# A mixture-of-experts stage on eight cores: the late closing and the router's search begin five tiles earlier

## The chip, the cores and the metric

The program runs on the 8 cores of one Trainium2 chip. Each core computes half a sequence's final result and nothing is exchanged between cores; the time is that of the slowest core, in device microseconds (us). Each core has five engines with queues of their own: PE (TensorE, matrix products; its weight loads are a row of their own, PEld), DVE (VectorE), ACT (ScalarE), POOL (GpSimd) and SP (SyncE). They wait for each other by semaphores alone. An engine works its instructions off in order, so a wait holds up all that stands behind it.

## The reference, cut to what matters

Two transformer layers with modulated layer norms. The stage that is changed is the first layer's feed-forward part:

```
x = x + ga * _L0_attn_ref(h, ...)
h = _layernorm(x, axis=-1) * (1 + cb) + sb
logits = jnp.einsum('bld,ed->ble', h, gate_weight)
kth_val = jnp.sort(logits.reshape(-1))[expert_k - 1]
gates = logits * (logits >= kth_val)
h1 = jax.nn.gelu(jnp.einsum('bld,ehd->bleh', h, w1) + b1, approximate=True)
y = jnp.einsum('bleh,edh->blde', h1, w2) + b2.T[None, None]
x = x + gb * jnp.einsum('blde,ble->bld', y, gates)
```

There are 4 sequences of 1024 tokens with 128 channels, and 8 experts of 512 hidden rows. The threshold `kth_val` is one value over the logits of all 4 sequences, so every core works out all of them and applies the experts to its own sequence only.

## The kernel before

The kernel lays channels across the 128 partitions and splits tokens into chunks of 512. Attention of layer 0 runs until 982 us of the span; the function `experts(..., layer=0)` follows, until 1106 us, and after it come a layer norm (`ln3`), the projection, attention and experts of layer 1.

In `experts` a *unit* is one expert on one chunk, and a *tile* is a quarter of a unit's 512 hidden rows. With 2 chunks and 8 experts there are 16 units and 64 tiles. Per tile t, PE runs `up(t + 4)` (three half-precision passes of 128x512, L1517 to L1519) and `down(t)` (three passes, L1530, L1531, L1534). Between them ACT computes the gelu (L1606) and a half-precision copy (L1598, `split`), POOL subtracts that copy from the gelu to get the low half (L1631), and DVE takes a unit's finished sum out of its bank after its fourth tile (the *eviction*, L1643).

Three further things are woven into the tiles by numbers:

- The *late closing*: the last pair of heads of the last sequence is closed inside this stage. After the tile `OUT_TILE` (5) PE runs `last_out`, after `MEAN_TILE` (7) `late_mean` and after `LATE_TILE` (10) `late_tokens`: 16 small products, 8 of squares for the variance (L1506) and 8 of centred values for the logits (L1507), two and two in turn, into one bank (`number`). DVE feeds them (L1668, L1674, L1681), ACT makes the squares in its iteration `MEAN_TILE + AHEAD + 1` (L1614; `AHEAD` is 4). ACT then takes the square root in its iteration `LATE_TILE + AHEAD + 1` (L1618, L1619), which needs a table load before and one after it, since the gelu uses another table. DVE waits for it (`late_logits`, L1688) and finishes the logits.
- The *search* for the threshold: 16 rounds of two bits, round k after tile `ROUND_FIRST + (ROUND_GAP * k) // 2`, that is tiles 16, 18, ... 46. In a round DVE counts three times over all logits (L1349), PE sums the counts across partitions (L1567, waiting for `r.counted`), and DVE turns the sum into the next bits (L1359 to L1361) and the next bounds (L1346). Between count and close DVE calls `evict_before(t)`, which takes out every unit that is complete by tile t.
- The *gates*: `GATES_AT` (49, 50). After tile 49 PE transposes the gates, and from tile 50 on it spreads one unit's gate over the partitions per tile (L1544) as long as `GATED[spread] <= t // HT - 1`, that is unit m from tile 4m + 4 on. DVE multiplies the unit by it (the *weighing*, L1734), adds it to the chunk's sum (L1749), and updates `xT` after a chunk's last unit (L1755). What is left after tile 63 follows behind the loop.

At its end PE runs 14 matmuls without use for the result (`WARM_EXPERTS`, L1583), which keep its clock up; they wait for nothing but the last gelu. The block of the next stage begins when the engines have left this one.

## Time and profile before

| | us |
|---|---|
| median of 3 runs (1332.3 to 1333.55) | 1332.87 |
| the profiled execution, time of the run | 1330.58 |
| its span on the slowest core (core 5) | 1328.8 |
| spans of cores 0 to 7 | 1320.8, 1325.9, 1322.0, 1327.5, 1318.5, 1328.8, 1319.2, 1321.9 |
| busy in the span: PE, DVE, POOL, ACT | 1224.0 (92%), 943.9 (71%), 801.4 (60%), 723.3 (54%) |

The span is from the first to the last instruction of a core, and the run's time is 1.8 us longer. Busy shares are averages over many stages with different limits; inside one stage the timeline of an engine and the releaser behind a gap tell who waits for whom. PEclk is the share of TensorE's full clock (2.4 GHz) that was granted.

### The profile page before, as it was taken

Reading aid. Unit: us, or ns where it says so; the run is one execution under the profiler, and the core shown is the slowest. Engines: PE = TensorE matmul, PEld = TensorE weight load, DVE = VectorE, ACT = ScalarE, POOL = GpSimd, SP = SyncE. Lnnn points to the kernel's source line nnn. Section 1 sums busy time; section 2 is a strip of 40 time slices with the busy share of each in tenths; the row PEclk is TensorE's granted clock in tenths of the full one; section 3 lists DMA queues with packets and bytes.
Section 4 is the critical chain, followed back from the end, with each engine's and each line's share of the span. In section 5 each row is a group of like instructions: output and inputs, shape, how many; then the busy total and the mean of one; then the engine's idle time right before and its main releaser. Section 6 shows DMA issues by size and latency. Waiting matters only on the chain. (4 is left out here: it accounts for less than half of the span.)

```text
span 1328.8 us, 25519 instructions; the slowest of 8 cores (1318.5 to 1328.8 us)
## 1 busy us (share of the span) xinstructions
PE 1224.0 (92%) x9809; PEld 520.2 (39%) x9809; DVE 943.9 (71%) x2216; ACT 723.3 (54%) x963; POOL 801.4 (60%) x576
## 2 busy tenths in 40 slices
PE   1499999999999999999999999999999998888897
PEld 1244444444444444444444444444434434111243
DVE  2767777777777767777767777777824888778245
ACT  1255655556655555555455545465557762267686
POOL 1446567775577666566665566665576770995066
PEclk9989999999999999999999999999999998579999
DMA  7000000000000000000000000000000001220000
GB/s 233 25 2 17 9 10 9 10 16 10 9 10 9 9 9 1 2 1 2 1 2 1 2 1 2 1 1 1 1 1 1 1 1 72 64 64 17 1 1 9
DMA packets 11372, 21.20 MB, mean 16 GB/s; under 512 B 1116, under 2 KB 5468, under 8 KB 10996
## 3 DMA queue, kind: packets, MB, share of 16 engines
q1 hardware_dynamic: 7092, 17.47, 4.2%
q10 hardware_dynamic: 4160, 2.10, 0.6%
q8 instruction: 79, 1.29, 0.4%
q14 instruction: 41, 0.34, 0.1%
HBM read 19.30 MB, written 0.26 MB: 15 GB/s over the span
## 5 line engine op out<-in xcount | busy, mean ns | idle before, releaser
L1127 POOL TENSOR_TENSOR total<-total,probs 128x1024 f32<-128x1024 f32 (+2 forms) x320 | 547.6, 1711 | 336.6 <-PE o L867 316.8
L989 ACT ACTIVATE probs<-pair_banks 128x1024 f32<-128x1024 f32 (+2 forms) x320 | 240.1, 769 | 301.2 <-PE pair_banks L857 161.1
L1194 DVE CUSTOM_DVE_ANT_0 masked<-pair_banks,consts_sb 128x384 bf16<-128x384 f32 (+3 forms) x512 | 222.7, 486 | 31.9 <-PE pair_banks L896 28.4
L867 PE MATMUL o<-probs,values 128*64 128x512 f32 (+3 forms) x1280 | 242.4, 482 | 0.5 <-ACT probs L989 0.5
L1197 DVE TENSOR_REDUCE maxima<-pair_banks 128x2 f32<-128x1024 f32 x128 | 156.8, 1225 | 20.8 <-PE pair_banks L896 16.2
L1631 POOL TENSOR_TENSOR hidden_low<-active,hidden_high 128x512 f16<-128x512 f32 x100 | 116.6, 1175 | 48.7 <-ACT hidden_high L1598 43.7
L896 PE MATMUL pair_banks<-k_high,q_high 64*128 64x512 f16 (+3 forms) x768 | 128.2, 331 | 7.3 <-DVE maxima L1194 2.7
L841 PE MATMUL pair_banks<-q_high,k_high 64*128 64x512 f16 (+3 forms) x768 | 126.9, 327 | 4.1 <-ACT probs L989 3.5
L843 PE MATMUL pair_banks<-q_high,k_low 64*128 64x512 f16 (+3 forms) x768 | 125.2, 323 | 0.0
L857 PE MATMUL pair_banks<-shift,shift_rows 64*128 64x512 f16 (+3 forms) x768 | 125.1, 323 | 0.0
L845 PE MATMUL pair_banks<-q_low,k_high 64*128 64x512 f16 (+3 forms) x768 | 125.1, 323 | 0.0
L867 PEld LDWEIGHTS o<-probs,values 128*64 128x64 f32 x1280 | 69.6, 135 | 103.0 <-issue 100.9
L2136 DVE TENSOR_REDUCE quad_maxima<-small 128x1 f32<-128x512 f32 x128 | 79.1, 681 | 20.2 <-PE small L1989 19.7
L1284 DVE SCALAR_TENSOR_TENSOR xT<-pair_banks,mod,xT 128x1024 f32<-128x1024 f32 x31 | 39.8, 1284 | 75.3 <-PE pair_banks L948 75.3
L1606 ACT ACTIVATE active<-hidden,cols 128x512 f32<-128x512 f32 x100 | 68.9, 690 | 34.2 <-PE hidden L1519 30.0
L896 PEld LDWEIGHTS pair_banks<-k_high,q_high 64*128 64x128 f16 x768 | 37.1, 93 | 112.5 <-issue 44.0
L989 ACT ACTIVATE total<-pair_banks 128x1024 f32<-128x1024 f32 x64 | 62.0, 1021 | 28.7 <-PE pair_banks L857 28.7
L841 PEld LDWEIGHTS pair_banks<-q_high,k_high 64*128 64x128 f16 x768 | 37.3, 94 | 99.9 <-DVEq L1186 31.5
L1182 DVE SCALAR_TENSOR_TENSOR q_low<-pair_banks,bqk,q_high 128x1024 f16<-128x1024 f32 x32 | 41.1, 1284 | 47.0 <-ACT q_high L1001 47.0
L2083 ACT ACTIVATE probs<-scores 128x1024 f32<-128x1024 f32 x64 | 61.5, 1022 | 14.7 <-PE scores L2009 13.7
L1218 DVE RECIPROCAL compact<-sums_turned 32x16 f32<-32x16 f32 x248 | 60.7, 245 | 3.9
L948 PE MATMUL pair_banks<-normed,w_out 128*128 128x512 f32 x124 | 60.7, 612 | 3.0 <-ACT values L1038 3.0
(341 smaller groups left out, 2462.7 us busy)
## 6 DMA issues: line engine op xcount, KB each, us to landing
w_raw<-in_w SPq DMA_DIRECT2D x16, 256.0 KB, 2.6
mlp_raw<-in_up SPq DMA_DIRECT2D x9, 256.0 KB, 2.7
mlp_raw<-in_down SPq DMA_DIRECT2D x9, 256.0 KB, 2.7
xT<-in_xT SPq DMA_DIRECT2D x1, 2048.0 KB, 21.5
tokens<-in_L_attn_x ACTq DMA_DIRECT2D x3, 512.0 KB, 27.8
w_qkv_raw<-in_w_qkv SPq DMA_DIRECT2D x3, 512.0 KB, 16.1
rope_sb<-in_rope SPq DMA_DIRECT2D x1, 1536.0 KB, 8.3
wmod<-in_wmod SPq DMA_DIRECT2D x1, 768.0 KB, 10.6
```

The lines of the kernel that those rows point to most:

```text
L841: pe.matmul(out[:, s, 0:n], k_high[par][rows, keys], q_high[par][rows, here], start=True, stop=False)
L843: pe.matmul(out[:, s, 0:n], k_low[par][rows, keys], q_high[par][rows, here], start=False, stop=False)
L845: pe.matmul(out[:, s, 0:n], k_high[par][rows, keys], q_low[par][rows, here], start=False, stop=False)
L857: pe.matmul(out[:, s, 0:n], chip.shift_rows[rows, :], shift[par][rows, here], start=False, stop=True).then_inc(score_ready, 1)
L867: pe.matmul(o_psum[DH0 * s:DH0 * (s + 1), c, q0 - c * CHUNK:q0 - c * CHUNK + n], v[i % 2][:, j, s, :], probs_of(i, u)[:, s, :], start=(j = ...
L896: first, ins = (pe.matmul(out[:, s, 0:n], q_high[par][rows, k * P:(k + 1) * P], k_high[par][rows, c * CHUNK:c * CHUNK + n], start=True, st ...
L989: nc.scalar.activation(probs_of(i, u), src[:, :, 0:unit(u)[3]], ACT.Exp, scale=SCALE).then_inc(probs_ready, 1)
L1127: nc.gpsimd.tensor_tensor(acc, acc, probs_of(i, u), ALU.add).then_inc(added, 1)
L1194: nc.vector.tensor_tensor_reduce(masked[turn.bank][:, s, 0:n], src[:, s, 0:n], const(chip, "mask_strip")[:, CHUNK - n:], 1.0, LOWEST, ALU. ...
L1197: nc.vector.tensor_reduce(maxima[:, :, c, k:k + 1].rearrange("p s k -> p (s k)"), src[:], AX_X, ALU.max).then_inc(free, 1)
L1631: nc.gpsimd.tensor_tensor(low[t % RING][:], active[t % RING][:], high[t % RING][:], ALU.subtract).then_inc(low_ready, 1)
L2136: nc.vector.tensor_reduce(maxima[g % 2][:, j, k, c:c + 1], small[bank][:], AX_X, ALU.max).then_inc(small_free[bank], 1)
```

## The change

All numbers of the weave move: `OUT_TILE`, `MEAN_TILE`, `LATE_TILE` from 5, 7, 10 to 4, 6, 8; the search from tiles 16 to 46 to tiles 11 to 41; the gates from (49, 50) to (44, 45). Three smaller edits go with them. `late_tokens` runs its 8 variance products first, into a bank of their own (`gate[0]`), and counts `late_done` once after them and once after the 8 products of the logits. ACT's square roots move from iteration 15 to iteration 12, and the one over the early tokens goes ahead of the wait. DVE copies the shifts (L1688 before) before it waits for the roots. No instruction is added or removed.

```diff
--- before.py
+++ after.py
@@ -576,11 +576,11 @@
                 nc.vector.tensor_tensor(chunk(chip.h_low, u), h32[u][:], chunk(chip.h_high, u), ALU.subtract)
 
 
-ROUND_FIRST, ROUND_GAP = 16, 4
-GATES_AT = ((49, 50), (12, 14))
-
-
-OUT_TILE, MEAN_TILE, LATE_TILE = 5, 7, 10
+ROUND_FIRST, ROUND_GAP = 11, 4
+GATES_AT = ((44, 45), (12, 14))
+
+
+OUT_TILE, MEAN_TILE, LATE_TILE = 4, 6, 8
 
 
 UNITS = [(0, 0), (0, 1), (1, 1), (4, 1), (2, 1), (1, 0),
@@ -1454,7 +1454,7 @@
             deviation, token_inverse = late("deviation", [P, NTILE]), late("token_inverse", [P, NTILE])
             logit_shift, scaled = late("logit_shift", [P, BATCH, EXPERTS]), late("scaled", [P, NTILE, EXPERTS])
             EARLY = NTILE - OWN_TILES
-            token_var, at = number[:, CHUNK // 4:CHUNK // 4 + OWN_TILES], CHUNK // 2
+            token_var, at = gate[0][:, 0:OWN_TILES], CHUNK // 2
             raw = number[:, at:at + (OWN_TILES + BATCH) * EXPERTS].rearrange("p (t e) -> p t e", e=EXPERTS)
 
             def late_chunk(c):
@@ -1499,13 +1499,12 @@
             def late_tokens():
 
                 pe.wait_ge(late_squares, 2)
-                for c in range(2):
-                    for i in range(CHUNK // P):
-                        at = slice(i * P, (i + 1) * P)
-                        tile = c * (CHUNK // P) + i
-                        pe.matmul(token_var[:, tile:tile + 1], square[c][:, at], chip.mean_ones[:, 0:1], start=True, stop=True)
-                        ins = pe.matmul(raw[:, tile, :], centred[c][:, at], chip.gate_scaled[:, LATE_BATCH, :], start=True, stop=True)
-                ins.then_inc(late_done, 1)
+                for weighted, to, by in ((square, lambda k: token_var[:, k:k + 1], chip.mean_ones[:, 0:1]),
+                                         (centred, lambda k: raw[:, k, :], chip.gate_scaled[:, LATE_BATCH, :])):
+                    for k in range(OWN_TILES):
+                        c, i = divmod(k, CHUNK // P)
+                        ins = pe.matmul(to(k), weighted[c][:, i * P:(i + 1) * P], by, start=True, stop=True)
+                    ins.then_inc(late_done, 1)
 
             def up(t):
                 n, k = t // (HT * UNIT_EXPERTS), t % (HT * UNIT_EXPERTS)
@@ -1612,12 +1611,12 @@
 
                         act.wait_ge(late_centred, c + 1)
                         nc.scalar.square(square[c][:], centred[c][:]).then_inc(late_squares, 1)
-                if layer == 0 and t == LATE_TILE + AHEAD + 1:
+                if layer == 0 and t == LATE_TILE + AHEAD:
+
+                    nc.scalar.activation(deviation[:, 0:EARLY], chip.token_squares[:], ACT.Sqrt, bias=chip.eps[:, 0:1], scale=1.0 / CH)
 
                     act.wait_ge(late_done, 4)
-                    nc.scalar.activation(deviation[:, EARLY:], token_var, ACT.Sqrt, bias=chip.eps[:, 0:1])
-                    nc.scalar.activation(deviation[:, 0:EARLY], chip.token_squares[:], ACT.Sqrt, bias=chip.eps[:, 0:1], scale=1.0 / CH)\
-                        .then_inc(deviation_ready, 1)
+                    nc.scalar.activation(deviation[:, EARLY:], token_var, ACT.Sqrt, bias=chip.eps[:, 0:1]).then_inc(deviation_ready, 1)
             split(TILES - 1)
 
         @block.gpsimd
@@ -1682,10 +1681,10 @@
 
             def late_logits():
 
-                dve.wait_ge(late_done, 4)
+                dve.wait_ge(late_done, 5)
+                link(nc.vector.tensor_copy(logit_shift[:], raw[:, OWN_TILES:, :]))
 
                 dve.wait_ge(deviation_ready, 1)
-                link(nc.vector.tensor_copy(logit_shift[:], raw[:, OWN_TILES:, :]))
                 link(nc.vector.reciprocal(token_inverse[:], deviation[:]))
                 for raw_logits, at, n in ((chip.raw_logits[:], 0, EARLY), (raw[:, 0:OWN_TILES, :], EARLY, OWN_TILES)):
                     here = slice(at, at + n)
```

PE, around `late_tokens`. Before, the end of tile 10 and the first six of 16 products that alternate:

```order
L1531 MATMUL y_0<-hidden_high_2,w12T 128x512
L1534 MATMUL y_0<-hidden_low_2,w12T 128x512
L1506 MATMUL number<-mean_ones,late_square 128x1
L1507 MATMUL number<-gate_scaled,late_centred 128x8
L1506 MATMUL number<-mean_ones,late_square 128x1
L1507 MATMUL number<-gate_scaled,late_centred 128x8
L1506 MATMUL number<-mean_ones,late_square 128x1
L1507 MATMUL number<-gate_scaled,late_centred 128x8
```

After, the end of tile 8, the products and the start of tile 9:

```order
L1529 MATMUL y_0<-hidden_high_0,w12T 128x512
L1530 MATMUL y_0<-hidden_high_0,w12T 128x512
L1533 MATMUL y_0<-hidden_low_0,w12T 128x512
L1506 MATMUL gate_0<-mean_ones,late_square 128x1 x8
L1506 MATMUL number<-gate_scaled,late_centred 128x8 x8
L1516 MATMUL hidden_1<-h_high,w12T 128x512
L1517 MATMUL hidden_1<-h_high,w12T 128x512
```

The products stand two tiles earlier, while `late_mean` stands one tile earlier, so two tiles instead of three lie between them.

DVE, first count and close of the search (y0_0 and y0_1 are the banks of finished units, number0 the bank with the summed counts). Before:

```order
L1349 TENSOR_SCALAR router0_below,router0_count<-logits0,router0_bound 128x256 x3
L1643 TENSOR_SCALAR y_sb0<-y0_0,cols 128x512
L1643 TENSOR_SCALAR y_sb0<-y0_1,cols 128x512
L1359 TENSOR_SCALAR router0_passed,router0_steps<-number0 128x3
L1360 CAST router0_digit<-router0_steps 128x1
L1361 SCALAR_TENSOR_TENSOR router0_key<-router0_digit,router0_key 128x1
L1332 TENSOR_SCALAR router0_flip<-router0_key 128x1
L1333 TENSOR_SCALAR router0_flip<-router0_flip 128x1
L1346 TENSOR_SCALAR router0_bound<-trial_bits_sb,router0_key,router0_flip 128x3
```

After:

```order
L1349 TENSOR_SCALAR router0_below,router0_count<-logits0,router0_bound 128x256 x3
L1642 TENSOR_SCALAR y_sb0<-y0_0,cols 128x512
L1359 TENSOR_SCALAR router0_passed,router0_steps<-number0 128x3
L1360 CAST router0_digit<-router0_steps 128x1
L1361 SCALAR_TENSOR_TENSOR router0_key<-router0_digit,router0_key 128x1
L1332 TENSOR_SCALAR router0_flip<-router0_key 128x1
L1333 TENSOR_SCALAR router0_flip<-router0_flip 128x1
L1346 TENSOR_SCALAR router0_bound<-trial_bits_sb,router0_key,router0_flip 128x3
```

The first round has one eviction in place of two. That of a round at tile 4m + 3 now takes out unit m, whose last product stands directly ahead of the round's sum on PE; before, it stood a tile ahead.

DVE, the end of the stage (gate0_0 and gate0_1 are the banks of spread gates). Before:

```order
L1734 TENSOR_TENSOR y_sb0<-y_sb0,gate0_1 128x512
L1749 TENSOR_TENSOR y_sb0<-y_sb0 128x512
L1734 TENSOR_TENSOR y_sb0<-y_sb0,gate0_0 128x512
L1749 TENSOR_TENSOR y_sb0<-y_sb0 128x512
L1734 TENSOR_TENSOR y_sb0<-y_sb0,gate0_1 128x512
L1749 TENSOR_TENSOR y_sb0<-y_sb0 128x512
L1643 TENSOR_SCALAR y_sb0<-y0_1,cols 128x512
L1734 TENSOR_TENSOR y_sb0<-y_sb0,gate0_0 128x512
L1749 TENSOR_TENSOR y_sb0<-y_sb0 128x512
L1734 TENSOR_TENSOR y_sb0<-y_sb0,gate0_1 128x512
L1749 TENSOR_TENSOR y_sb0<-y_sb0 128x512 x2
L1755 SCALAR_TENSOR_TENSOR xT<-y_sb0,mod,xT 128x512
```

After:

```order
L1733 TENSOR_TENSOR y_sb0<-y_sb0,gate0_0 128x512
L1748 TENSOR_TENSOR y_sb0<-y_sb0 128x512
L1733 TENSOR_TENSOR y_sb0<-y_sb0,gate0_1 128x512
L1748 TENSOR_TENSOR y_sb0<-y_sb0 128x512
L1642 TENSOR_SCALAR y_sb0<-y0_0,cols 128x512
L1733 TENSOR_TENSOR y_sb0<-y_sb0,gate0_0 128x512
L1748 TENSOR_TENSOR y_sb0<-y_sb0 128x512
L1642 TENSOR_SCALAR y_sb0<-y0_1,cols 128x512
L1733 TENSOR_TENSOR y_sb0<-y_sb0,gate0_1 128x512
L1748 TENSOR_TENSOR y_sb0<-y_sb0 128x512 x2
L1754 SCALAR_TENSOR_TENSOR xT<-y_sb0,mod,xT 128x512
```

Behind the last eviction stood two weighings (units 14 and 15), three additions and the update of `xT`; now one weighing (unit 15), two additions and the update stand there. Between the last two evictions stood four weighings; now one stands there.

## Rows read from the trace of the kernel before

**Rows 1.** Core 5 by stretch: length; PE, PEld, DVE, ACT, POOL busy (count); PEclk; DMA; GB/s.
```profile
984.70:1021.50 36.80, 36.80 (x171) 18.30 (x172) 14.26 (x37) 27.86 (x46) 20.94 (x18) 0.91 0.01 1
1012.70:1016.10 3.40, 3.40 (x10) 1.16 (x9) 0.07 (x1) 3.10 (x6) 1.15 (x1) 0.50 0.00 0
1098.50:1106.20 7.70, 5.97 (x17) 1.95 (x17) 7.51 (x13) 0.00 (x0) 0.00 (x0) 0.78 0.00 0
1165.00:1178.00 13.00, 12.06 (x58) 1.55 (x50) 7.63 (x13) 6.40 (x7) 12.25 (x10) 0.50 0.22 61
```

**Rows 2.** The last of these stretches on core 4.
```profile
1165.00:1178.00 13.00, 11.16 (x72) 2.38 (x73) 11.02 (x21) 10.90 (x13) 12.25 (x10) 1.00 0.22 62
```

**Rows 3.** Timeline of PE: start us, length us, what [idle before, releaser].
```profile
1008.53 0.28 PE L1506 MATMUL number<-mean_ones,late_square 128*128 128x1 f32 x2
...
1012.02 0.38 PE L1517 MATMUL hidden<-h_high,w12T 128*128 128x512 f16 x1
...
1017.59 0.38 PE L1517 MATMUL hidden<-h_high,w12T 128*128 128x512 f16 x1
...
1018.88 0.38 PE L1517 MATMUL hidden<-h_high,w12T 128*128 128x512 f16 x1
...
1021.47 0.17 PE L1567 MATMUL number<-router_count,ones 128*128 128x3 f32 x1
...
1034.85 0.39 PE L1567 MATMUL number<-router_count,ones 128*128 128x3 f32 x2
...
1038.39 0.39 PE L1567 MATMUL number<-router_count,ones 128*128 128x3 f32 x2 [0.55 <-DVE router_below L1349]
...
1041.43 0.38 PE L1567 MATMUL number<-router_count,ones 128*128 128x3 f32 x2
```

**Rows 4.** Timeline of ACT: the late squares.
```profile
1006.65 1.15 ACT L1614 ACTIVATE late_square<-late_centred 128x512 f32<-128x512 f32 x2
```

**Rows 5.** Timeline of DVE: statistics, first counts, one search round.
```profile
1016.03 0.19 DVE L1688 COPY late_logit_shift<-number 128x32 f32<-128x32 f32 x1 [9.24 <-ACT late_deviation L1619]
...
1019.37 0.48 DVE L1349 TENSOR_SCALAR_CACHE_REDUCE router_below<-logits,router_bound 128x256 bf16<-128x256 f32 x1
...
1034.71 0.75 DVE L1643 TENSOR_SCALAR y_sb<-y,cols 128x512 f32<-128x512 f32 x1
...
1035.75 0.94 DVE L1361 SCALAR_TENSOR_TENSOR router_key<-router_digit,router_key 128x1 int32<-128x1 int32 x1
```

**Rows 6.** Timeline of POOL in that search round.
```profile
1034.22 2.45 POOL L1631 TENSOR_TENSOR hidden_low<-active,hidden_high 128x512 f16<-128x512 f32 x2 [1.09 <-ACT hidden_high L1598]
```

**Rows 7.** Timeline of PE: first spread, last product, warming matmuls.
```profile
1077.49 0.38 PE L1544 MATMUL gate<-gates_b,gate_sel 24*128 24x512 bf16 x1
...
1098.12 0.38 PE L1534 MATMUL y<-hidden_low,w12T 128*128 128x512 f16 x1
...
1101.27 4.88 PE L1583 MATMUL hidden<-h_high,w12T 128*128 128x512 f16 x14
```

**Rows 8.** Timeline of DVE in the closing.
```profile
1085.07 0.67 DVE L1734 TENSOR_TENSOR y_sb<-y_sb,gate 128x512 f32<-128x512 f32 x1
...
1085.66 1.20 DVE L1749 TENSOR_TENSOR y_sb<-y_sb 128x512 f32<-128x512 f32 x1
...
1086.79 0.68 DVE L1734 TENSOR_TENSOR y_sb<-y_sb,gate 128x512 f32<-128x512 f32 x1
...
1088.50 0.74 DVE L1643 TENSOR_SCALAR y_sb<-y,cols 128x512 f32<-128x512 f32 x1
...
1091.94 0.67 DVE L1734 TENSOR_TENSOR y_sb<-y_sb,gate 128x512 f32<-128x512 f32 x1
...
1095.37 0.67 DVE L1734 TENSOR_TENSOR y_sb<-y_sb,gate 128x512 f32<-128x512 f32 x1
...
1098.43 0.68 DVE L1749 TENSOR_TENSOR y_sb<-y_sb 128x512 f32<-128x512 f32 x1
...
1105.39 0.75 DVE L1755 SCALAR_TENSOR_TENSOR xT<-y_sb,mod,xT 128x512 f32<-128x512 f32 x1
```


## The prediction

> **What bounds the kernel now.** I looked at the spans of the cores first: nothing passes between them, so the slowest, core 5 with 1328.8 us, sets the time, and a gain must come on every core. Next came busy time by stretch, to see which engine limits the changed stage where. From the stage's first matmul to the first round of the search, 984.7 to 1021.5 us, PE is busy for all 36.80 us, and for 3.4 us of them at half its clock (0.50 of 2.4 GHz, so 1.2 GHz) right behind the small products of `late_tokens` [rows 1]. There PE is the bound. In the closing, 1098.5 to 1106.2 us, PE is mostly busy with warming matmuls and DVE is busy for 7.51 of 7.70 us: DVE is the bound [rows 1].
>
> Then the timelines, engine by engine. A tile costs PE 1.29 us (1017.59 to 1018.88), and a pair of rounds, four tiles, takes 1034.85 to 1041.43 = 6.58 us. Four tiles alone are 5.18; the rest is the two sums and PE waiting for DVE's counts, once per pair by 0.55 us or more [rows 3]. So the search is a loop through DVE and PE. In the closing PE starts its last product of tile 63 at 1098.12 and ends it 0.38 later, at 1098.50 [rows 7]; DVE ends at 1105.39 + 0.75 = 1106.14 [rows 8]. The stage has a tail of 7.64 us in which DVE alone still weighs and adds. This tail is what can be won.
>
> **The change part by part.** I split the stage at two marks: PE's sum of the first round (1021.47 [rows 3]) and PE's first spread (1077.49 [rows 7]). Between the marks the same 16 rounds and 34 tile steps stand before and after, so what counts is when the first mark comes and how long the closing behind the second takes.
>
> *Before the first mark.* Five tiles fewer stand ahead of it: 5 x 1.295 = 6.5 us earlier. `last_out` and `late_mean` both move by one tile, as does everything DVE does for them, so they meet as before. The products move by two tiles, but their squares only by one: the squares end at 1006.65 + 1.15 = 1007.80 [rows 4] and would end near 1006.50; PE reaches the products at 1008.53 [rows 3] and would reach them at 1008.53 - 2.59 = 1005.94. The slack of 0.73 becomes a wait of 0.56, with the semaphore 0.6 us. Queued behind it on PE are tiles 9 to 11 and the first sum, so it is on the path.
>
> Is DVE ready for a sum that comes so early? The products take 1008.53 to 1012.02 = 3.49 us [rows 3], so the logits' products end at 1006.54 + 3.49 = 1010.03. From the copy of the shifts to the last count DVE needs 1016.03 to 1019.37 + 0.48, 3.8 us [rows 5]. That gives 1014.1 with a semaphore, against 1021.47 - 6.5 + 0.6 = 1015.6 on PE: 1.5 us of slack, no wait. This cover rests on two things. One is ACT: today DVE waits 9.24 us for the roots [rows 5], which come only after the gelu of tile 15, whose matmuls stand behind the products. In iteration 12 no gelu behind the products is ahead of them; their table load runs beside the products, and they need only the first half of these, so I let them come before 1010.03. The other is the slow clock behind the products. Without it PE would come 3.4 / 2 = 1.7 us earlier, wait 0.2 for DVE, and the sum would gain 1.5. The two table loads hold up ACT's gelus of tiles 13 and 14 while PE is in the products and delivers no new tile to ACT; PE did not wait for them before either, as it is busy throughout [rows 1].
>
> *Between the marks.* Evictions and rounds change places. A round at tile 4m + 3 takes out a unit whose last product has just ended, where it used to be a tile old. In the settled loop PE's sum waits for the counts and the product is over by then, so the eviction (start 1034.71 [rows 5], while the sum starts at 1034.85 [rows 3]) slips by 0.1 to 0.2 us. Behind it L1361 lasts 0.94 us for one element per partition, and ends with POOL's pair, at 1034.22 + 2.45 = 1036.67 [rows 5, 6]; without POOL it would take about the 0.16 of its kind, so 0.78 us of a slip is swallowed there. In the first round PE is late instead, and the eviction delays the close by 0 (hidden by the same wait, or made good by the one eviction less) to 0.55 us. I take 0.1, near the lower end, as the next wait is at hand. Sum between the marks: 0.1, bounds -0.5 and 0.7.
>
> *The closing.* Before: 1106.14 - 1077.49 = 28.65 us. After, 19 tiles instead of 14 stand behind the gates, and 15 spreads instead of 14 fall into the loop. A weighing and an addition take DVE 0.60 + 1.13 = 1.72 us beside POOL (1085.07 to 1086.79), and 0.60 + 0.60 when POOL is done (an addition is 1.20 long at 1085.66 and 0.68 at 1098.43) [rows 8]. PE's tile with a spread takes the same 1.72. Evictions are absorbed: 1088.50 to 1091.94 holds one and is twice 1.72 [rows 8]. So spread 13 (tile 58) comes 13 x 1.72 = 22.4 us after the first. DVE is behind by then: the update of `xT` after chunk 0 stretches one step to 1091.94 to 1095.37 = 3.43, 1.7 us too long; the first unit of chunk 1 has no addition and gives 1.1 back; the lag from spread to weighing, 0.7 to 0.8 before the update, is 1.4 for unit 10 and 2.1 after the eviction at tile 56. Weighing 13 starts at 24.5. From there only DVE's own work counts: weighing 13 and addition 12 (1.2), eviction 14, weighing and addition (1.9), eviction 15, weighing (1.3), two additions (1.5), update (0.75): 6.6 us, end at 31.1, take 31.0. PE ends tile 63 at 22.4 + 0.3 + 1.3 + 4 x 0.65 + 0.6 = 27.2, a little before DVE wants eviction 15 (27.5). The warming matmuls follow the last spread from 27.6 on and take 14 x 0.215 + 0.2 = 3.2 us at the full clock: 30.8, just under DVE. The closing is 2.35 us longer, while 5 tiles less stand ahead: the tail shrinks from 7.64 to about 3.8 us.
>
> *Sum:* -6.5 + 0.6 + 0.1 + 2.35 = -3.45 us, rounded to -3.4. On the profiled execution 1328.8 becomes 1325.4, the run 1330.58 becomes 1327.2. That run lies 2.3 us under the median of 1332.87; from the median I get **1329.5**. Bounds of the terms: waits 0.3 to 1.0, between the marks -0.5 to 0.7, closing 1.4 to 3.4, together -5.3 to -1.4.
>
> Three to four additions (units 9 to 11, perhaps 12) come to lie beside POOL, each 0.53 us longer; that is in the 2.35. The Trainium skill (SBUF — State Buffer, "SBUF: two separate sides") says that a DVE operation with two SBUF inputs and a GpSimd operation that reads SBUF exclude each other for a whole instruction. It speaks against this change. By that rule each of four such additions could lose up to a whole POOL operation. The trace agrees that an addition ends with POOL's operation, but it never loses more than 0.53 to 0.8.
>
> **The rivals.**
>
> A. *PE's clock takes the place of DVE.* Before, the closing had a slow stretch too (0.78 over the tail), and the 14 warming matmuls took 4.88 us [rows 1, 7], unseen since DVE ended with them. If the last stretch ran at 1.2 GHz, they would take 14 x 0.43 = 6.0 us and end at 33.6: 2.6 us given back, gain 0.8. For it: PE has only 3.8 us left there. Against: the slow stretch before followed three spreads with gaps, which go. The same family: 0.6 us of waiting now stands ahead of 3.5 us of small products, and the slow stretch behind them could be twice as long; 1.7 us given back, gain 1.7. The Trainium skill (TensorE: Matmul & The Clock Gate, "What's actually happening") says that the slow clock is the default state and activity lifts it. That is this rival's rule; the half speed behind the products agrees with it. Chance 0.16, no change that can be measured.
>
> B. *DVE falls further behind in the closing* (the additions meet POOL at worse moments, 0.5 us each over four, and PE's spreads then wait): 2 us given back, gain 1.4. Chance 0.09, no change.
>
> C. *Slower: the search loop slips by one POOL operation.* If the eviction, which now waits for the product ahead of the sum, delays L1361 by more than the 0.78 us it has, the wait reaches the next POOL operation, 2.45 / 2 = 1.23 us on [rows 6]. That would come in each of 8 rounds: 9.8 us lost against 3.4 gained, 6.4 slower, 1339.3. Against: the slip is 0.1 to 0.2. Chance 0.05.
>
> D. *The slow cores of layer 1.* From 1165 to 1178 core 5 runs at 0.50 while core 4 runs at 1.00 [rows 1, 2]. If the shift ends this on all slow cores, 13 / 2 = 6.5 us more are won (1323); if it holds on for longer, 6.5 are lost and 3.1 remain slower (1336). Nothing in the change touches it. Chance 0.03 and 0.03.
>
> **How the numbers follow.** The forecast has 0.64, and time 1328 to 1330.2. A and B lie at 1331.2 to 1332.1, C at 1339.3, D at 1323 and 1336. About 0.2%, 2.7 us, is what a measurement of this kernel can tell from no change, so faster means below 1330.2. Of the forecast's 0.64 some 0.04 fall short of it. Faster: 0.60 + 0.03 = 0.63; the same: 0.16 + 0.09 + 0.04 = 0.29; slower: 0.05 + 0.03 = 0.08. The range from 1327.7 to 1332.3 holds the forecast, A and B and leaves out some 0.15.
>
> **What would show it.** Right: the small products start near 0.6 us after a gap on PE that ends with ACT's squares; the roots end before the products; the first sum comes some 31 us after PE's first matmul of the stage (36.8 before) and 1 to 2 us after DVE's last count; rounds still come 6.58 us a pair; DVE ends 31 us after the first spread and under 4 us after tile 63. Wrong: a gap on PE ahead of the first sum, pairs over 6.8 us, warming matmuls that end after DVE's update, or a layer 1 that takes another time than before on the slowest core.

## The result, and the profile after

| | before | after |
|---|---|---|
| median of the device time, us (8 runs each) | 1333.21 | 1329.81 |
| ratio after to before, 95% interval | | 0.9972, 0.996 to 0.9984 |
| the profiled execution, time of the run, us | 1330.58 | 1330.96 |
| its slowest core and span, us | core 5, 1328.8 | core 7, 1329.1 |
| spans of cores 0 to 7 after, us | | 1327.4, 1322.7, 1317.9, 1322.3, 1327.1, 1323.0, 1324.8, 1329.1 |

The median fell by 3.4 us, and I had forecast 1329.5. One of the eight executions of each kernel ran with a die at a lower clock and took some per cent longer; such executions count in the medians, but every ratio in this document leaves them out. The two profiled executions, however, differ by 0.4 us the other way, and they don't show a shorter stage. I read five marks off the timelines of every core: PE's first matmul of the stage, its sums of the first, second and last round, its first spread, and the end of DVE's update. The last line runs from the first matmul to the first one of `ln3`. All in us:

| | before, 8 cores | after, 8 cores | forecast |
|---|---|---|---|
| first matmul to first sum | 36.8 to 37.2 | 31.9 to 33.9 | 30.9 |
| first to second sum | 4.0 to 4.3 | 4.9 | see below |
| second to last sum | 45.8 | 46.1 (5 cores), 47.6 to 47.8 (3 cores) | see below |
| first spread to DVE's end | 28.65 | 31.33 | 31.0 |
| of that, after PE's last product (tail) | 7.64 | 3.77 | 3.8 |
| the stage, mean of the cores (lowest to highest) | 122.2 (121.8 to 123.6) | 122.4 (121.5 to 123.9) | 118.4 on core 5, from 121.8 |

For the middle lines I had forecast 0.1 us more between the first and the last sum (bounds -0.5 and 0.7); against the mean of 50.0 before it is 1.0 to 2.7 more. The slowest core before has 984.7 us ahead of the stage, 121.8 in it and 222.3 behind it; the slowest after has 984.2, 122.4 and 222.4. So the tail went as planned, and something earlier ate all of it.

**The closing, as predicted.** PE on core 7 (timeline as in [rows 7]): first spread, last product, warming matmuls.

```profile
1075.03 0.38 PE L1543 MATMUL gate<-gates_b,gate_sel 24*128 24x512 bf16 x1
...
1102.20 0.39 PE L1533 MATMUL y<-hidden_low,w12T 128*128 128x512 f16 x1 [0.25 <-POOL hidden_low L1630]
...
1102.84 3.19 PE L1582 MATMUL hidden<-h_high,w12T 128*128 128x512 f16 x14
```

DVE on the same core (compare [rows 8]): the last additions, weighing and update.

```profile
1098.73 1.13 DVE L1748 TENSOR_TENSOR y_sb<-y_sb 128x512 f32<-128x512 f32 x1
...
1102.63 0.75 DVE L1642 TENSOR_SCALAR y_sb<-y,cols 128x512 f32<-128x512 f32 x1
1103.49 0.69 DVE L1733 TENSOR_TENSOR y_sb<-y_sb,gate 128x512 f32<-128x512 f32 x1
1104.09 1.48 DVE L1748 TENSOR_TENSOR y_sb<-y_sb 128x512 f32<-128x512 f32 x2
1105.61 0.75 DVE L1754 SCALAR_TENSOR_TENSOR xT<-y_sb,mod,xT 128x512 f32<-128x512 f32 x1
```

The last product ends at 1102.59, DVE at 1106.36. The 14 warming matmuls take 3.19 us (4.88 before) and end at 1106.03, 0.33 under DVE. An addition takes 1.13 beside POOL and 0.74 alone. POOL beside the addition at 1098.73:

```profile
1098.16 1.16 POOL L1630 TENSOR_TENSOR hidden_low<-active,hidden_high 128x512 f16<-128x512 f32 x1 [0.50 <-ACT hidden_high L1597]
```

POOL ends at 1099.32 and the addition 0.54 us later, at 1099.86: it stands still until POOL is done and then takes its own time.

**The part before the first sum, not as predicted.** PE on core 7 (compare [rows 3]).

```profile
1007.18 1.95 PE L1506 MATMUL gate<-mean_ones,late_square 128*128 128x1 f32 x16 [0.74 <-ACT late_square L1613]
1008.99 1.93 PE L1506 MATMUL number<-gate_scaled,late_centred 128*128 128x8 f32 x16
...
1012.48 0.63 PE L1516 MATMUL hidden<-h_high,w12T 128*128 128x512 f16 x1
...
1016.34 0.28 PE L1566 MATMUL number<-router_count,ones 128*128 128x3 f32 x2
...
1021.21 0.39 PE L1566 MATMUL number<-router_count,ones 128*128 128x3 f32 x2 [1.98 <-DVE router_below L1349]
```

ACT (compare [rows 4]) and DVE (compare [rows 5]) in the same place.

```profile
1005.98 1.15 ACT L1613 ACTIVATE late_square<-late_centred 128x512 f32<-128x512 f32 x2
...
1009.52 0.32 ACT L1616 ACTIVATE late_deviation<-token_squares,eps 128x24 f32<-128x24 f32 x1
1009.74 0.25 ACT L1619 ACTIVATE late_deviation<-gate,eps 128x8 f32<-128x8 f32 x1
```

```profile
1010.95 0.19 DVE L1685 COPY late_logit_shift<-number 128x32 f32<-128x32 f32 x1 [5.02 <-PE number L1506]
...
1014.69 0.08 DVE L1349 DVE_READ_ACCUMULATOR router_below<-logits,router_bound 128x1 f32 x1
1016.54 0.75 DVE L1642 TENSOR_SCALAR y_sb<-y,cols 128x512 f32<-128x512 f32 x1 [1.77 <-PE y L1533]
...
1017.59 0.81 DVE L1361 SCALAR_TENSOR_TENSOR router_key<-router_digit,router_key 128x1 int32<-128x1 int32 x1
...
1018.81 1.02 DVE L1346 TENSOR_SCALAR router_bound<-trial_bits_sb,router_key,router_flip 128x3 int32<-128x3 int32 x1
1019.87 0.48 DVE L1349 TENSOR_SCALAR_CACHE_REDUCE router_below<-logits,router_bound 128x256 bf16<-128x256 f32 x1
```

Core 7 by stretch (columns as in [rows 1]): up to the first sum, and the first round.

```profile
984.20:1016.40 32.20, 31.44 (x142) 15.56 (x143) 13.02 (x35) 22.84 (x37) 16.71 (x14) 0.87 0.01 2
1016.40:1021.30 4.90, 2.92 (x16) 1.24 (x14) 4.40 (x14) 3.13 (x6) 3.55 (x4) 1.00 0.00 0
```

What is to be seen: PE waits 0.74 us for the squares. Grouped, the products take 3.6 us; a stretch at half the clock follows (0.63 instead of 0.38 us per matmul). DVE's counts are ready at 1014.77, PE's sum starts at 1016.34, so nothing waits there. But the eviction starts only at 1016.54, after PE's last product of tile 11; the close then takes 0.81 and 1.02 us for two operations of one and three elements per partition (0.15 to 0.29 in an undisturbed round), and PE stands still for 1.98 us before the second sum, against 1.17 before the change. Half clock follows again from 1021.7 on (its matmuls, not shown, take 0.63 us). The mean clock up to the first sum is 0.87 here, 0.91 in [rows 1]. Both have a second half-speed stretch of 3.4 us at the very start of the stage (984.3 to 987.7 here), which the prediction overlooked in the 0.91 and which every version has. The rest of the difference is a stretch at 0.81 of 2.4 GHz, which is neither of the clock's two usual levels.

### The profile page after: what moved, and what is told of

It is laid out like the page before. It is cut to its first block and busy times, and to the rows that moved or that the text cites. A ratio compares the mean times of both kernels' runs of the same rounds, so it can differ in the third digit from the quotient of the medians.

```text
span 1329.1 us, 25517 instructions; the slowest of 8 cores (1317.9 to 1329.1 us)
## 1 busy us (share of the span) xinstructions
PE 1220.7 (92%) x9809; PEld 519.1 (39%) x9809; DVE 943.8 (71%) x2216; ACT 723.9 (54%) x963; POOL 801.2 (60%) x576
## 5 line engine op out<-in xcount | busy, mean ns | idle before, releaser
L1194 DVE CUSTOM_DVE_ANT_0 masked<-pair_banks,consts_sb 128x384 bf16<-128x384 f32 (+3 forms) x512 | 222.8, 487 | 31.9 <-PE pair_banks L896 28.4
```

The costliest lines, as they stand in the source:

```text
L1194: nc.vector.tensor_tensor_reduce(masked[turn.bank][:, s, 0:n], src[:, s, 0:n], const(chip, "mask_strip")[:, CHUNK - n:], 1.0, LOWEST, ALU. ...
```

## Experiments

Three sessions, each on another chip (A, B and C here) and beside the kernel before on the same chip. "Cores" is the mean span over all cores and compared runs, less the same of the kernel before; it is steadier than the slowest core. "Stage" is the mean stage in the profiled execution, less the 122.2 us of before.

| kernel | ratio, 95% interval | cores, us | stage, us | first sum | 1st to 2nd sum | 2nd to last sum |
|---|---|---|---|---|---|---|
| kernel before, again (B) | 1.0002 (0.999 to 1.0013) | +0.1 | +0.1 | 36.8 to 37.2 | 4.1 | 45.8 |
| change, again (A) | 1.0020 (1.0011 to 1.0029) | +2.4 | +0.7 | 32.95 | 4.87 | 46.1, six cores 47.5 to 47.8 |
| change, again (C) | 1.0005 (0.9994 to 1.0016) | +1.2 | +0.4 | 32.93 | 4.88 | 46.1 or 47.8 |
| closing early only (A) | 1.0021 (1.001 to 1.0032) | +3.4 | +1.8 | 39.4 | 3.44 | 46.1 |
| search and gates early only (C) | 1.0013 (1.0004 to 1.0023) | +1.9 | +1.2 | 35.4 | 4.97 | 45.8 to 47.6 |
| change, roots late (C) | 1.0010 (1.0 to 1.002) | +2.4 | +0.9 | 35.1 | 3.19 | 46.1 |
| change, older evictions (A) | 0.9986 (0.9975 to 0.9997) | -0.4 | -1.9 | 32.94 | 3.44 | 46.1 |
| change, filler of 12 (B) | 0.9997 (0.9981 to 1.0013) | +0.9 | +0.7 | 32.94 | 4.88 | 46.1 or 47.8 |
| change, filler of 20 (C) | 1.0011 (1.0001 to 1.0021) | -0.8 | -2.1 | 29.98 or 33.12 | 4.19 or 4.87 | 46.1 or 47.8 |
| change, `LATE_TILE` 9 (A) | 0.9969 (0.9957 to 0.9981) | -4.2 | -4.2 | 30.1, one core 31.95 | 3.76 | 46.1 |
| the same, products alternating (B) | 0.9970 (0.9957 to 0.9982) | -4.7 | -4.2 | 30.2, one core 31.95 | 3.61 | 46.1 |
| `LATE_TILE` 9 and older evictions (B) | 0.9959 (0.9944 to 0.9974) | -4.1 | -4.5 | 30.1, one core 31.95 | 3.76 | 45.8 |

**The change again, on chip A.** Nothing edited.

> The changed kernel once more, unaltered, for a second trace. In the first trace of it the stage of experts 0 was no shorter than before on the mean of the cores (from PE's first product to the first of the next stage 122.4 us against 122.2), though the run as a whole is 3.4 us faster. Its eight cores all had a stretch of 4.5 to 13.6 us with a granted clock of 0.81 just ahead of the search, which the trace of before does not have. Theory 1 (the stretch at 0.81 comes by chance and has nothing to do with the change): it is absent or elsewhere here, the part before the first round takes 31 to 32 us and the stage 119 to 120.5, 2 to 3 us less than before. Theory 2 (the denser or differently ordered products bring it on): it is at the same place again, the part before the first round takes 32 us or more on most cores and the gain must lie elsewhere. Time 1329.5 to 1330.5, ratio 0.997 to 0.998.

Neither theory came in: the stretch at 0.81 is absent, but the stage isn't shorter. Slower than before here, by 0.2%, though its own median (1329.91) is that of the first measurement (1329.81); the kernel before has 1326.93 here and had 1333.21 there. The stage is cleaner than in the first profile: no stretch at 0.81, the first sum at 32.9 to 33.0 on all cores. PE on core 3, and two stretches of it (columns as in [rows 1]).

```profile
1003.95 1.95 PE L1506 MATMUL gate<-mean_ones,late_square 128*128 128x1 f32 x16 [0.74 <-ACT late_square L1613]
1005.76 3.33 PE L1506 MATMUL number<-gate_scaled,late_centred 128*128 128x8 f32 x16
1008.94 0.59 PE L1516 MATMUL hidden<-h_high,w12T 128*128 128x512 f16 x1
...
1014.74 0.28 PE L1566 MATMUL number<-router_count,ones 128*128 128x3 f32 x2
...
1019.61 0.56 PE L1566 MATMUL number<-router_count,ones 128*128 128x3 f32 x2 [1.98 <-DVE router_below L1349]
```

```profile
1007.00:1013.00 6.00, 6.00 (x20) 3.41 (x21) 3.52 (x18) 2.48 (x3) 0.00 (x0) 0.51 0.00 0
...
1019.70:1023.10 3.40, 3.40 (x10) 1.47 (x11) 2.06 (x11) 1.20 (x2) 0.26 (x1) 0.50 0.00 0
```

The small products themselves slow down halfway (the second group, that of the logits, takes 3.33 instead of 1.93 us), and the half-speed stretch lasts until 1012.7: 6.8 us in the clock's record, where the kernel before has 3.4. Then come the gap of 1.98 and, on six cores, a second stretch of 3.4 us at half clock.

**The closing alone.** The change with its search and gates at the old tiles:

```diff
-ROUND_FIRST, ROUND_GAP = 11, 4
-GATES_AT = ((44, 45), (12, 14))
+ROUND_FIRST, ROUND_GAP = 16, 4
+GATES_AT = ((49, 50), (12, 14))
```

> The late closing moved as in the change, with search and gates left at tiles 16 and 49, 50. Theory 1 (the gain is the tail of DVE behind tile 63 alone): the tail stays at 7.6 us, the wait of 0.6 us before the products is paid, the first round comes at 36.8 + 0.6 = 37.4 us, the eviction's place is as before; time 0.5 us over before, ratio 1.0000 to 1.0010. Theory 2 (the earlier closing is worth something by itself, by its roots off ACT's way or another clock): ratio below 0.999.

The first sum comes at 39.4, where theory 1 had 37.4. That is 2.6 us later than in the kernel before with the same tiles ahead of it: 0.74 for the gap, 1.7 for a half-speed stretch of 6.8 instead of 3.4 us, and 0.1 for the grouped products. So the loss is in the closing's own edits, and the early search isn't needed for it.

**`LATE_TILE` 9.** Three tiles between `late_mean` and the products, as before the change:

```diff
-OUT_TILE, MEAN_TILE, LATE_TILE = 4, 6, 8
+OUT_TILE, MEAN_TILE, LATE_TILE = 4, 6, 9
```

> The changed kernel with the products after tile 9 in place of 8, so that three tiles lie between mean and products again. My theory: the gap of 0.5 to 0.6 us ahead of the products goes, DVE's last count comes 0.7 us later and still before PE's first sum or at it; 0.3 to 0.6 us faster than the change, ratio to before 0.9965 to 0.998. Rival: the counts come too late (ACT's roots wait behind one more tile), PE waits at the first sum and the 0.6 us come back there; same as the change.

The best edit of one number. PE on core 3:

```profile
1004.35 1.84 PE L1506 MATMUL gate<-mean_ones,late_square 128*128 128x1 f32 x16
1006.05 1.93 PE L1506 MATMUL number<-gate_scaled,late_centred 128*128 128x8 f32 x16
...
1011.89 0.39 PE L1566 MATMUL number<-router_count,ones 128*128 128x3 f32 x2 [1.30 <-DVE router_below L1349]
...
1015.65 0.39 PE L1566 MATMUL number<-router_count,ones 128*128 128x3 f32 x2 [0.77 <-DVE router_below L1349]
```

No gap, no half clock behind the products on seven of eight cores, and PE is now so early that it waits 1.30 us for DVE's counts. The first sum comes at 30.1, which is 6.7 us before that of the kernel before: five tiles and the half-speed stretch give 6.5 + 1.7, and this wait and the grouping take 1.4 back. I had expected 0.3 to 0.6 us over the change; the stage is 4.9 us shorter than the change's on the same chip, because the stretch goes together with the gap.

**Older evictions.** The search asks only for units that are complete a tile earlier:

```diff
-                    evict_before(t)
+                    evict_before(t - 1)
```

> The changed kernel with evict_before(t - 1) in the search, so that an eviction never waits for the product directly ahead of the round's sum; evictions fall into the rounds at tiles 13, 17, ... instead of 11, 15, .... My theory: the first round of the change takes 4.87 us to the second against 4.06 to 4.29 before because the eviction there starts behind the sum and slips the close past POOL; without it 3.9 to 4.3, a gain of 0.6 to 1.0 us, and pairs of rounds stay at 6.58: 0.6 to 1.0 us faster than the change. Rival (the wait is POOL's alone, whichever instruction meets it): first to second round stays at 4.8 to 4.9.

DVE and then PE on core 3, first close:

```profile
1014.42 0.16 DVE L1359 TENSOR_SCALAR_CACHE_REDUCE router_passed<-number 128x3 f32<-128x3 f32 x1 [2.80 <-PE number L1566]
...
1015.38 0.78 DVE L1346 TENSOR_SCALAR router_bound<-trial_bits_sb,router_key,router_flip 128x3 int32<-128x3 int32 x1
```

```profile
1014.10 0.28 PE L1566 MATMUL number<-router_count,ones 128*128 128x3 f32 x2
...
1017.54 0.39 PE L1566 MATMUL number<-router_count,ones 128*128 128x3 f32 x2 [0.55 <-DVE router_below L1349]
```

DVE starts the close right behind the sum; PE waits 0.55 instead of 1.98 us, and the stretch behind the second sum is gone on all eight cores. Worth 1.4 us per core and 1.4 to 1.7 more where that stretch was: 2.6 us of stage on average.

**The kernel before, again, on chip B.**

> The kernel before, unaltered, profiled on this chip. Ratio to the kernel before 1.000 by every theory. What it tells is where the change lost on the last chip. Theory S (the stage itself gives the gain back, on every chip): stage total (first product to the end of DVE) 122 us as on the first chip, with 36.8 us up to the first sum, one slow stretch of 3.4 us behind the products, tail 7.64; the altered kernel's 121.7 to 123.5 is then no gain anywhere, and the 3.4 us measured on the first chip come from layer 1 of the slowest core. Rival T (the kernel before is better here than on the first chip): its slow stretch is missing and the first sum comes after 35.1 us, stage total 120.4.

Its stage is that of the first profile to a few hundredths (121.8 to 123.6, tail 7.65). Theory S stands so far: the stage of before is the same here, and the altered stage was no shorter in either of its profiles. Where the 3.4 us of the first measurement come from this doesn't tell.

**`LATE_TILE` 9 with older evictions.**

> The change with LATE_TILE 9 and, in the search, evictions of units complete a tile earlier: both suspected losses taken out together. If they are separate costs: first sum 30.1 us after the first product, second sum 3.4 to 3.8 us later, all later rounds 46.1, closing 31.3, stage total 117.4 to 117.8, ratio 0.9955 to 0.997, equal to or up to 0.4 us better than LATE_TILE 9 alone. If the eviction's slip is what started the second slow stretch only when the first was there, nothing is gained over LATE_TILE 9 alone (0.997). Rival: later evictions hold a bank that PE needs, PE waits at its last product of a unit, stage 0.5 to 1 us per wait longer.

The best version, and faster than the kernel before, though only three executions stand behind the ratio of 0.9959: stage 117.5 to 117.7 on seven cores. Over `LATE_TILE` 9 alone the evictions bring 0.3 us, all in the later rounds; the two ratios' intervals overlap. In the change they brought 2.6; with `LATE_TILE` 9 the first round is already down to 3.76 and has no slow stretch behind it.

**A filler in the gap.** Nothing moves; PE has work where it waited:

```diff
                 pe.wait_ge(late_squares, 2)
+                for _ in range(12):
+                    pe.matmul(number[:, 0:P], w_up[:, 0, 0, :], chip.h_high[:, 0:P], start=True, stop=True)
```

(The new lines stand ahead of the wait.)

> The change, with 12 matmuls of 128 columns without use for the result (about 0.66 us at the full clock) in front of PE's wait for the squares, so that PE has work where it waited 0.74 us. Gap theory (the wait ahead of the small products makes the slow stretch twice as long): the stretch behind the products shrinks from 6.8 to 3.4 us or less, the first sum comes 31.2 us after the first product (32.9 without the filler), stage total 1.7 us under that of the change. Rival A (the place of the products behind only two tiles, or their grouping, does it): stretch 6.8 us as before, first sum 32.9 to 33.0, ratio as that of the change, 1.002.

My gap theory fell. PE on core 5:

```profile
1001.13 0.83 PE L1502 MATMUL number<-h_high,w12T 128*128 128x128 f16 x12
1002.02 1.95 PE L1509 MATMUL gate<-mean_ones,late_square 128*128 128x1 f32 x16
1003.83 3.39 PE L1509 MATMUL number<-gate_scaled,late_centred 128*128 128x8 f32 x16
...
1012.81 0.28 PE L1569 MATMUL number<-router_count,ones 128*128 128x3 f32 x2
```

The gap is gone (the fillers take 0.89 us of PE's time), the products start at the same time (22.14 us after the first matmul), and the half-speed stretch is 6.8 us as before; first sum 32.94. What the 0.74 us costs is 0.74 us, not the clock.

**Products alternating.** `LATE_TILE` 9, with the 16 products two and two in turn and one count at the end (only the new lines are shown; the loops by group are gone):

```diff
+                for k in range(OWN_TILES):
+                    c, i = divmod(k, CHUNK // P)
+                    at = slice(i * P, (i + 1) * P)
+                    pe.matmul(token_var[:, k:k + 1], square[c][:, at], chip.mean_ones[:, 0:1], start=True, stop=True)
+                    ins = pe.matmul(raw[:, k, :], centred[c][:, at], chip.gate_scaled[:, LATE_BATCH, :], start=True, stop=True)
+                ins.then_inc(late_done, 2)
```

> LATE_TILE 9 as in the best version so far, with the products of squares and of logits two and two in turn as in the kernel before, and ACT's root waiting for all 16. If the grouping keeps the clock up: a slow stretch of 3.4 us comes back behind the products and the first sum comes 31.8 us or more after the first product (30.1 with the grouping), ratio 0.998 or more. If the distance from late_mean alone does it: no slow stretch, first sum 30.1 to 30.5, the roots about 1.7 us later, covered if the first sum still waits no longer than 1.3 us for the counts; if not covered, up to 1.7 us more wait at the first sum, with no slow stretch.

First sum 30.13 to 30.25 on seven of eight cores. Six of them have no slow stretch; on core 2 one of 3.4 us begins 27.1 us after the first matmul, and PE's wait for the counts hides most of it. The version with grouped products and older evictions has the same on one core. So the grouping isn't what keeps the clock up, and it buys 0.1 us.

**A longer filler.** 20 instead of 12 matmuls, meant to start the products later than in the change.

```diff
-                for _ in range(12):
+                for _ in range(20):
```

> The change with 20 instead of 12 matmuls of 128 columns without use in front of the products: they end some 0.4 us after the squares, so the small products start at 22.55 us after the stage's first matmul instead of 22.15, which is when they start with LATE_TILE 9 (where no slow stretch follows on 7 of 8 cores). Nothing else of the weave differs from the change. Moment theory (what decides is when the small products fall, against a schedule of the clock that runs on its own): no slow stretch behind them on most cores, first sum 30.0 to 30.3 us after the first product (32.9 with the change, in spite of 0.4 us more work), stage total 117.5 to 118.5, ratio near 0.997. Rival (it is the distance from late_mean in tiles, or the tile that stands ahead): slow stretch of 6.8 us as before, first sum 33.3, stage total over 121.7, ratio 1.000 to 1.003.

I had reckoned on 22.55 us after the first matmul; it was 22.37 or 22.38 on all eight, some 0.2 later than in the change. PE on core 0 and on core 3 of this one execution, each with one stretch of equal length (columns as in [rows 1]):

```profile
1006.28 1.28 PE L1502 MATMUL number<-h_high,w12T 128*128 128x128 f16 x20
1007.40 1.90 PE L1509 MATMUL gate<-mean_ones,late_square 128*128 128x1 f32 x16
1009.16 3.15 PE L1509 MATMUL number<-gate_scaled,late_centred 128*128 128x8 f32 x16
...
1018.15 0.28 PE L1569 MATMUL number<-router_count,ones 128*128 128x3 f32 x2
```

```profile
1010.00:1016.50 6.50, 6.50 (x22) 3.74 (x23) 3.51 (x18) 2.72 (x4) 0.25 (x1) 0.50 0.00 0
```

```profile
1004.43 1.28 PE L1502 MATMUL number<-h_high,w12T 128*128 128x128 f16 x20
1005.55 1.90 PE L1509 MATMUL gate<-mean_ones,late_square 128*128 128x1 f32 x16
1007.30 1.93 PE L1509 MATMUL number<-gate_scaled,late_centred 128*128 128x8 f32 x16
...
1013.15 0.38 PE L1569 MATMUL number<-router_count,ones 128*128 128x3 f32 x2
...
1017.34 0.38 PE L1569 MATMUL number<-router_count,ones 128*128 128x3 f32 x2 [1.20 <-DVE router_below L1349]
```

```profile
1008.20:1014.70 6.50, 6.49 (x37) 3.40 (x37) 4.97 (x23) 4.71 (x8) 2.15 (x2) 1.00 0.00 0
```

Same program, same execution, and the products start 22.37 us (core 0, matmul at 985.03) and 22.38 us (core 3, at 983.17) after the core's first matmul of the stage. Cores 0, 2 and 5 get 6.8 us at half clock, the other five none: first sum at 33.12 against 29.98. What PE was given, and when, is the same; what differs is the core.

The clock's record shows in what the cores differ. On every core the granted clock falls to half once at the start of the stage, for 3.4 us, but not at the same moment of the kernel's work. Core 7 (no stretch behind the products) and core 0, each in the first microsecond after its first matmul:

```profile
984.70:985.70 1.00, 1.00 (x4) 0.43 (x5) 0.00 (x0) 1.00 (x1) 0.00 (x0) 0.82 0.00 0
985.03:986.03 1.00, 1.00 (x5) 0.38 (x5) 0.00 (x0) 1.00 (x1) 0.00 (x0) 0.85 0.00 0
```

Means of 0.82 and 0.85 put the fall 0.65 and 0.71 us after the first matmul. On the five cores without a stretch behind the products it comes after 0.23 to 0.65 us, on the three with one after 0.71 to 0.73. The three versions with `LATE_TILE` 9 agree: in each it is the core on which this fall comes last, after 0.98 to 1.12 us, that gets the 6.8 us (cores 0, 5 and 3, so no fixed core), and no other core is later than 0.87. In the change on chip A the second stretch, behind the second sum, comes on the six cores where the fall is 0.34 us or more after the first matmul, and not on the two where it is 0.30 or less. So the clock's changes aren't in step with the kernel, and how the two lie against each other tells on every one of these cores whether the stretch comes.

The moment theory holds in this, and the rival (distance in tiles, the tile ahead) can't make five cores go without the stretch; but I had expected it gone on nearly all. With the products at 22.1 to 22.2 us, in the change and its versions on chips A, B and C, no core that was read escaped, wherever its fall lay. Whether the later start or the eight more fillers ahead of it freed five cores here isn't separated. Stages are 123.6 and 118.1, and since the slowest core sets the time, three of eight cores are enough for a ratio of 1.0011.

**The change a third time, on chip C.**

> The change, unaltered, a third time. On the first chip it took 0.9972 of the kernel before, on the second 1.0020; stage totals were 121.5 to 123.9 and 121.7 to 123.5 us, against 121.8 to 123.6 of the kernel before in both its profiles. If the stage gives everything back, as these say, what is left is whose slowest core has the long slow stretch of layer 1 (44 us instead of 31): ratio between 0.999 and 1.002, six cores or more with a second slow stretch behind the second sum and with the long one in layer 1. Rival: the gain of the first chip is real there and depends on the chip: ratio near 0.997 again, with stretches at 0.81 of the clock in front of the products as on the first chip.

1.0005: no change that can be measured. In this execution two cores of one die ran at 0.81 of the clock for 159 us in an earlier stage, so only cores 0 to 3 were read: first sum 32.91 to 32.94, stage 121.7 or 123.4, the latter on the two with the second stretch.

**Roots late.** ACT's roots behind the gelu of tile 13, as before:

```diff
-                if layer == 0 and t == LATE_TILE + AHEAD:
+                if layer == 0 and t == LATE_TILE + AHEAD + 1:
```

> The change, but ACT's square roots in iteration LATE_TILE + AHEAD + 1 = 13 as in the kernel before, so behind the gelu of tile 13, whose matmuls on PE stand behind the products. If the earlier roots are needed (my prediction): DVE's counts come some 1.3 us later or more (2.6 at half clock), which uses up the 2 us by which they are ready before PE's sum in the change; first sum 33 to 34.5 us after the first product, ratio up to 1.001 above that of the change. If not: everything as in the change, first sum 32.9.

PE on core 3:

```profile
1001.79 1.95 PE L1506 MATMUL gate<-mean_ones,late_square 128*128 128x1 f32 x16 [0.73 <-ACT late_square L1613]
...
1014.93 0.39 PE L1566 MATMUL number<-router_count,ones 128*128 128x3 f32 x2 [2.18 <-DVE router_below L1349]
```

PE waits 2.18 us for the counts, the first sum is at 34.5 to 35.7, later than I had said. So the early roots are needed. Of these 2.2 us (35.14 against 32.94 in the mean) little is left in the stage, 123.1 against 122.9 on chip A: with the sum so late the product of tile 11 is over when the counts are done, the first round takes 3.19 instead of 4.87, and no core has the second stretch (46.11 against 47.3 in the mean); 0.8 go into the way from the last sum to the first spread.

**Search and gates alone.** The kernel before with the search from tile 14 and gates at 47 and 48:

```diff
-ROUND_FIRST, ROUND_GAP = 16, 4
-GATES_AT = ((49, 50), (12, 14))
+ROUND_FIRST, ROUND_GAP = 14, 4
+GATES_AT = ((47, 48), (12, 14))
```

> The kernel before with only the search and the gates two tiles earlier (search from tile 14, gates 47 and 48); the late closing stays at tiles 5, 7 and 10 with its alternating products. DVE's first counts end 35.2 us after the first product and cannot come earlier, so PE waits 0.7 to 1.1 us at the first sum, which comes at 35.2 to 35.5 instead of 36.8. The slow stretch behind the products stays at 3.4 us, since they fall at the same moment. Tail 7.64 less 1.3 to 2.2, stage total 120.0 to 121.2, ratio 0.998 to 1.000. Rival: the wait at the first sum starts a slow stretch of its own, 1.7 us more, total 122 or over, ratio over 1.000.

The first sum comes at 35.2 on three cores, up to 35.8, as DVE's counts allow, and the tail falls to 5.44. But the second sum is 4.97 behind the first and six cores get a second half-speed stretch there: stage 121.7 on two cores, 123.7 to 124.2 on six. The rival came in, though its stretch lies behind the second sum, not the first.

## Why the prediction was right in its number and wrong in its sum

The forecast of the median was met, but by luck: the terms that it was added up from don't come to -3.4 when they are measured.

- *Five tiles fewer, -6.5.* Right as far as the parts tell: 36.8 - 6.5, with 0.74 for the gap, 1.7 for the longer stretch and 0.1 for the grouped products, is 32.85, and the change has 32.95.
- *The wait for the squares, +0.6.* Right: 0.74 us, 0.56 forecast.
- *The half-speed stretch stays at 3.4 us.* Wrong, and this is the step that failed first. It is 6.8 us in the change on chips A and C. 0.74 + 1.7 = 2.4 are then lost ahead of the first sum where I had 0.6; the measured 32.95 is 2.0 above my 30.9. This is the second half of rival A. I gave it, and the first half with it, 0.16; and I blamed the wait. The filler shows that the wait isn't the cause. What goes with it, core by core, is where the products fall against the clock's own changes (longer filler: 6.8 us on three cores, none on five, the same work at the same time). In the first profile five cores had 3.4 us and three 6.8, but on all eight the clock was at 0.81 for 4.5 to 13.6 us ahead of the products or beside them, first sum 31.9 to 33.9.
- *DVE's counts are ready in time.* Right: on core 7 1.6 us before the sum (1.5 forecast), though both came 1.1 to 1.2 us later than forecast, and only because the roots come early (roots late: first sum 2.2 us later).
- *Between the marks, +0.1 with a bound of 0.7.* Wrong: the term was mis-sized. First to second sum went from 4.0 to 4.3 up to 4.9, since the eviction, for which I had taken the lower end, waits for PE's tile 11 and moves two operations on a few elements into POOL's subtractions (0.81 and 1.02 us, with POOL busy 3.55 of 4.90). The later rounds cost 0.3 and, on 3 of 8 cores (6 of 8 on chip A), a further stretch at half clock, 1.4 to 1.7. Rival C came in the first round alone, where the close ran into two of POOL's operations; from the second sum to the last the search takes 46.1 us against 45.8.
- *The closing, +2.35.* Nearly right: 31.33 - 28.65 = 2.68. Tail 3.77 (3.8 forecast), warming matmuls 0.33 under DVE. Rival B didn't come, and neither did the first half of A: no core of the change has half clock in the closing. It was the kernel before that had it, on one core in the first profile and two in the second, where its warming matmuls ended 1.2 to 1.5 us after DVE. On the rule that I weighed, my reading of the trace was wrong: an addition doesn't end with POOL's operation but 0.54 us after it (1099.32 and 1099.86 above). The Trainium skill (SBUF — State Buffer, "SBUF: two separate sides") has the later of the two stand fully blocked until the first is done, and the trace agrees. What an addition loses is what is left of POOL's operation when it starts; that took it to 1.13 us, as before, so the bound from the rows held.

Taken together: -6.5 + 2.4 + 1.1 + 2.7 = -0.3 on a core without the second stretch, and +1.4 with it. The profiled stages agree (-0.5 and +1.3 on chip A, where the cores divide; +0.2 in the mean of the first profile). So my -3.4 isn't what the stage gained.

Why the median of the first measurement fell by 3.4 nevertheless is open. The same kernel gave 1.0020 and 1.0005 on chips A and C. The medians of the change itself lie close together, 1329.8, 1329.9 and 1328.2; it is the kernel before that was slow in the first session, 1333.2 against 1326.9 to 1328.5 on chips A, B and C, and its one profile there (1330.58) doesn't show where.

What differs between cores of one kernel lies mostly outside the stage: on the 16 cores of the two profiles of before, 980 to 985 us pass ahead of the stage and 215.8 to 223.7 behind it, the latter with the half-speed stretch of layer 1 (31 us long on ten cores, 37 to 48 on six). In both profiles the slowest core is one with a long one. Rival D had named this place, and the profiles hint that it came in part: in the first two profiles of the change eleven of 16 cores have the long one, and the time behind the stage is 221.0 and 219.1 us in the mean against 218.5. The stage has only 0.7 of the +2.4 in the "cores" column on chip A, so some of the rest may lie there. Nothing of the change touches layer 1, and how it comes about was not tried.

## What to carry to other kernels

A gap or a group of tiny matmuls on TensorE is not priced by its own length alone. The same instructions at the same time cost 0 or 3.1 us here, by where they fell against the clock's own changes, so give such a term both ends and try a neighbouring place (one tile later brought 4.9 us of stage). When a loop's work is moved earlier, look at what each round now asks for last: an eviction of a unit one tile older took 2.6 us out of the stage of the change. And where a median moves by less than the cores differ, check that the stage that was edited moved too, and repeat on another chip.

## What was unexpected of the hardware

- One program in one execution: with the products 22.37 or 22.38 us after the first matmul of the stage, 6.8 us at half clock behind the small products on three cores and none on five. The Trainium skill (TensorE: Matmul & The Clock Gate, "What's actually happening") says that the window which the clock's monitor looks at runs freely and isn't reset by a kernel. These cores agree: the first fall of the granted clock comes 0.23 to 0.73 us after the first matmul in this execution, and the three cores on which it comes last are those with the slow stretch. It also says that activity lifts the throttle; 0.89 us of matmuls put into the gap didn't change the stretch (6.8 us with them and without).
- Granted clock of 0.81 on all eight cores, 4.5 to 13.6 us long, in the middle of dense fp16 matmuls, in the first profile of the change and in no other one in this stage. The Trainium skill (TensorE: Matmul & The Clock Gate, "Seeing it yourself") names a peak-current limiter with such a level for dies on which several cores run dense matmuls. The trace agrees with the level; what set it off isn't shown.
- DVE operations on one and three elements per partition took 0.81 and 1.02 us beside POOL and 0.16 and 0.29 in the next round, and both came in one close. The first ended with POOL's subtraction (1018.40 against 1018.38). In the kernel before the longest in [rows 5] is 0.94.
